# Next image pair's first normalisation and first scores issued in the last block of the channel attention, with ScalarE tables loaded by hand

## The edit

Layer 3's last block of each pair now also carries the next pair's first normalisation: from tile 4 to tile 19 TensorE issues a mean subtraction at one tile and the average of squares at the next. VectorE instead of ScalarE copies and squares; ScalarE takes Ln and Exp strip by strip. The next pair's first queries, keys and scores are issued around the last denominators. The bias is added strip by strip. The first pair gets a prologue, and the last pass prepares a pair that nobody uses, from a repeated load. Tables of ScalarE are loaded by hand: one with both Ln and Exp, one for Gelu.

```diff
+LN_EXP, GELU = "natural_log_exp_and_others", "gelu_and_others"
...
+def norm_step(b, t):
+    return divmod(t - SPREAD - 1, 2) if b == BLOCKS - 1 and SPREAD < t <= SPREAD + 2 * STRIPS else (None, None)
...
+            sp.wait_ge(s_hi, pairs * DUOS * 2)
+            sp.dma_start(x[:, :], xd(pairs - 1)(a["x"])).then_inc(s_x, WAITED)
             store(pairs - 1)
+            sp.wait_ge(s_x, WAITED * (pairs + 1))
...
-                nc.gpsimd.tensor_tensor(x[:, :], x[:, :], vec[:, PB:PB + 1].broadcast_to([128, N]), ALU.add).then_inc(s_xb, 1)
-
                 for s in range(STRIPS):
+                    xs = x[:, s * SC:s * SC + SC]
+                    nc.gpsimd.tensor_tensor(xs, xs, vec[:, PB:PB + 1].broadcast_to([128, SC]), ALU.add).then_inc(s_xb, 1)
...
+            nc.scalar.preload_act_table_set(LN_EXP)
...
+            def rstd_strip(pair, s):
+                act.wait_ge(s_var, pair * 2 * STRIPS + s + 1)
+                cs = slice(s * SC, s * SC + SC)
+                nc.scalar.activation(lv[:, cs], ps[:, 7, 0:SC], ACT.Ln, bias=vec[:, EP:EP + 1]).then_inc(s_ln, 1)
+                act.wait_ge(s_ln, pair * 2 * STRIPS + s + 1)
+                nc.scalar.activation(lv[:, cs], lv[:, cs], ACT.Exp, scale=-0.5).then_inc(s_rstd0, 1)
+            def queries_out(pair, s):
+                act.wait_ge(s_qmm, pair * STRIPS + s + 1)
+                nc.scalar.activation(q[:, :, 0:T], ps[:, 6, 0:SC].rearrange("p (w t) -> p w t", t=T),
+                                     ACT.Identity, bias=vec[:, QB:QB + 1]).then_inc(s_q, 1)
+            def keys_out(pair, s):
+                act.wait_ge(s_kmm, pair * STRIPS + s + 1)
+                for i in range(2):
+                    last = nc.scalar.activation(k[:, i, :, :].rearrange("p w t -> p (w t)"), ps[:, 4 if s else 7, 0:SC],
+                                                ACT.Identity, bias=kb[:, i:i + 1], scale=image[:, i:i + 1])
+                last.then_inc(s_k, 1)
+            for s in range(STRIPS):
+                rstd_strip(0, s)
+            queries_out(0, 0)
+            keys_out(0, 0)
...
-                norm(1)
+                norm()
+                nc.scalar.preload_act_table_set(GELU)
...
+                nc.scalar.preload_act_table_set(LN_EXP)
...
-                nc.scalar.activation(warm[:, 1:2], warm[:, 0:1], ACT.Exp)
...
+                        s, late = norm_step(b, t - 1)
+                        if late == 1:
+                            rstd_strip(pr + 1, s)
                 sums_out(BLOCKS - 1)
+                queries_out(pr + 1, 0)
+                keys_out(pr + 1, 0)
...
+            def center_strip(pair, s):
+                if s >= 1:
+                    pe.wait_ge(s_xc, pair * 2 * STRIPS + s)
+                else:
+                    pe.wait_ge(s_x, pair * WAITED + WAITED)
+                mm(ps[:, 6, 0:SC], center[:, :], x[:, s * SC:s * SC + SC], start=True, stop=True).then_inc(s_ctr, 1)
+            def variance_strip(pair, s):
+                pe.wait_ge(s_sq, pair * 2 * STRIPS + s + 1)
+                if s >= 1:
+                    pe.wait_ge(s_ln, pair * 2 * STRIPS + s)
+                mm(ps[:, 7, 0:SC], mean[:, :], sq[:, s % 2, :], start=True, stop=True).then_inc(s_var, 1)
+            def flat(w):
+                return w[:, :, :, :].rearrange("p h i d -> p (h i d)")
+            def queries(pair, s):
+                pe.wait_ge(s_xn, pair * STRIPS + s + 1)
+                if s >= 1:
+                    pe.wait_ge(s_v, pair * STRIPS + s)
+                else:
+                    pe.wait_ge(s_xc, pair * 2 * STRIPS + STRIPS)
+                mm(ps[:, 6, 0:SC], flat(wq), xc[:, s * SC:s * SC + SC], start=True, stop=True).then_inc(s_qmm, 1)
+            def keys(pair, s):
+                if s >= 2:
+                    pe.wait_ge(s_pt, half_strip(pair, s - 2, 1) + 1)
+                elif s == 0:
+                    pe.wait_ge(s_ln, pair * 2 * STRIPS + STRIPS)
+                mm(ps[:, 4 if s else 7, 0:SC], flat(wk), xc[:, s * SC:s * SC + SC], start=True, stop=True).then_inc(s_kmm, 1)
+            def scores(pair, s, g):
+                if g == 0:
+                    pe.wait_ge(s_q, pair * STRIPS + s + 1)
+                    pe.wait_ge(s_k, pair * STRIPS + s + 1)
+                if s >= 1:
+                    pe.wait_ge(s_sub, half_strip(pair, s - 1, g) + 1)
+                for w in range(WIN):
+                    for h in (2 * g, 2 * g + 1):
+                        r, d = slice(HB * h, HB * h + HB), w // 2
+                        last = mm(ps[TP * (w % 2):TP * (w % 2) + TP, h, d * 2 * T:(d + 1) * 2 * T], q[r, w, :], k[r, :, w, :],
+                                  start=True, stop=True)
+                last.then_inc(s_s, 1)
+            for s in range(STRIPS):
+                center_strip(0, s)
+                variance_strip(0, s)
+            queries(0, 0)
+            keys(0, 0)
+            for g in range(HP):
+                scores(0, 0, g)
...
-                norm(0)
...
+                        s, late = norm_step(b, t)
+                        if late == 1:
+                            variance_strip(pr + 1, s)
+                        if late == 0:
+                            center_strip(pr + 1, s)
...
+                queries(pr + 1, 0)
+                keys(pr + 1, 0)
                 denominators(BLOCKS - 1, SUMS - 1)
+                pe.wait_ge(s_p, (pr + 1) * BLOCKS * TILES)
+                scores(pr + 1, 0, 0)
                 spread_inverse(BLOCKS - 1)
+                scores(pr + 1, 0, 1)
...
+            def centered(pair, s):
+                n1 = pair * 2 * STRIPS + s
+                xs = xc[:, s * SC:s * SC + SC]
+                dve.wait_ge(s_ctr, n1 + 1)
+                v.tensor_copy(xs.rearrange("p (w r c) -> p w r c", r=WS, c=WS),
+                              ps[:, 6, 0:SC].rearrange("p (r w c) -> p w r c", r=WS, c=WS)).then_inc(s_xc, 1)
+                dve.wait_ge(s_xc, n1 + 1)
+                if s >= 2:
+                    dve.wait_ge(s_var, n1 - 1)
+                v.tensor_tensor(sq[:, s % 2, :], xs, xs, ALU.mult).then_inc(s_sq, 1)
+            def normalise(pair, s):
+                cs = slice(s * SC, s * SC + SC)
+                dve.wait_ge(s_rstd0, pair * STRIPS + s + 1)
+                v.tensor_tensor(xc[:, cs], xc[:, cs], lv[:, cs], ALU.mult).then_inc(s_xn, 1)
+            def norm_ahead(pair):
+                for s in range(STRIPS + 2):
+                    if s < STRIPS:
+                        centered(pair, s)
+                    if s >= 2:
+                        normalise(pair, s - 2)
+            norm_ahead(0)
...
-                dve.wait_ge(s_rstd, pr * 4 + 1)
-                dve.wait_ge(s_xb, pr + 1)
-                dve.wait_ge(s_xc, pr * 2 * STRIPS + STRIPS)
-                v.memset(st[:, 15:16], 0.0)
...
-                normalise(0)
-                dve.wait_ge(s_rstd, pr * 4 + 2)
-                normalise(1)
...
-                    if s + 2 < STRIPS:
-                        normalise(s + 2)
...
+                norm_ahead(pr + 1)
                 invert(BLOCKS - 1)
                 finish(BLOCKS - 1)
```

More of the change, by code:

```diff
@@ L224, in program @@
         cmpw, cmpc = sb("cmpw", [128, 2, W]), sb("cmpc", [128, 3, C])
-        hidden, warm = sb("hidden", [64, 1]), sb("warm", [64, 2])
+        hidden = sb("hidden", [64, 1])
         parts, rest = sb("parts", [KP, 3, EC], BF16), sb("rest", [64, 2, EC])
@@ L242, in program @@
         s_ctr, s_sq, s_xc, s_var, s_ln, s_rstd = map(sem, ("centered", "squared", "xc_copied", "var_mm", "logvar", "rstd"))
-        s_xb = sem("x_biased")
+        s_xb, s_rstd0 = sem("x_biased"), sem("rstd_strip")
         s_xn, s_qmm, s_kmm, s_vmm, s_q, s_k, s_v = map(sem, ("xn", "q_mm", "k_mm", "v_mm", "q_out", "k_out", "v_out"))
@@ L313, in program @@
         WEIGHTS_IN = WAITED * len(loads)
-        ZEROED = 19
+        ZEROED = 18
         def xd(pr):
@@ L343, in _ @@
             for t in (wq[:, :, :, :], wk[:, :, :, :], wv[:, :, :, :], wproj[:, :, :], wfc1[:, :, :], wmag[:, :], wph[:, :, :],
-                      wqk[:, :], wv3[:, :], vec[:, :], w1[:, :], w2[:, :], warm[:, :], q[:, :, :], ex[:, :, :, :, :, :],
+                      wqk[:, :], wv3[:, :], vec[:, :], w1[:, :], w2[:, :], q[:, :, :], ex[:, :, :, :, :, :],
                       vh[:, :, :, :, :, :]):
@@ L412, in _, with norm @@
             act.wait_ge(s_setup, 1)
+            def rstd_strip(pair, s):
[18 more added lines that the diff above has]
+            keys_out(0, 0)
             with act.Fori(0, pairs) as pr:
-                def norm(which):
-                    n0 = pr * 2 * STRIPS + which * STRIPS
+                def norm():
+                    n0 = pr * 2 * STRIPS + STRIPS
                     for s in range(STRIPS + 1):
@@ L421, in norm @@
                                 act.wait_ge(s_var, n0 + s - 1)
[L422 to L430, removed]
+                            nc.scalar.activation(sq[:, s % 2, :], ps[:, s % 2, 0:SC], ACT.Square).then_inc(s_sq, 1)
```

(38 more changed lines are left out.)

## The program it belongs to

```python
# layer 0: windows of 7x7 tokens, 4 heads of 16
xw = windows(x)                                   # tokens x 64
xn = (xw - mean(xw)) * rsqrt(var(xw) + 1e-5) * ln1_g + ln1_b
q, k, v = split(xn @ qkv_w + qkv_b)
out = softmax(q @ k.T / 4) @ v @ proj_w + proj_b
xw2 = xw + out
xw3 = xw2 + gelu(layernorm2(xw2) @ fc1_w + fc1_b) @ fc2_w + fc2_b
# layers 1 and 2: per-patch mixing, drop block
# layer 3: attention over the 3136 pixels of an image
energy = (Wq x).T @ (Wk x)
out = (Wv x) @ softmax(energy).T + x
```

## The kernel as it stood

| what | value |
|---|---|
| median time | 9289.78 us |
| profiled execution: its time, its span | 9292.71 us, 9290.9 us |
| PE busy | 8025.6 us (86%) |
| DVE busy | 5575.8 us (60%) |
| ACT busy | 4795.2 us (52%) |
| POOL busy | 3947.2 us (42%) |
| chain that ended last | PE 62%, DVE 15%, issue 13%, ACT 7%, POOL 3% |
| mean granted TensorE clock | 0.929 |

### Profiler output for the unedited kernel

How to read it: one execution, slowest core, us unless ns; L and a number is a source line. 1 busy time by engine, 2 the same in 40 slices (tenths; PEclk the granted TensorE clock), 3 DMA queues, 4 the chain that set the end, 5 groups by cost and what they waited for, 6 DMA issues and landing times.

```text
span 9290.9 us, 264319 instructions
## 1 busy us (share of the span) xinstructions
PE 8025.6 (86%) x105962; PEld 3967.0 (43%) x105962; DVE 5575.8 (60%) x9800; ACT 4795.2 (52%) x6549; POOL 3947.2 (42%) x2198
## 2 busy tenths in 40 slices
PE   5888988889888898888979889798897988979889
PEld 3344443434434344443444434444344443444434
DVE  3756747567475674756747566475665756557465
ACT  4454554545545455454554545545455454554545
POOL 1452534525345253452524426244262443625435
PEclk9898999989999898998989989899898998989989
DMA  0000000000000000000000000000000000000000
GB/s 12 9 9 8 2 9 9 9 8 2 16 2 9 8 2 16 2 9 8 2 16 2 9 8 2 15 2 9 8 2 15 2 9 8 2 15 2 9 1 9
DMA packets 14826, 70.65 MB, mean 8 GB/s; under 512 B 8673, under 2 KB 9409, under 8 KB 9409
## 3 DMA queue, kind: packets, MB, share of 16 engines
q1 hardware_dynamic: 13504, 52.37, 1.5%
HBM read 26.67 MB, written 25.69 MB: 6 GB/s over the span
## 4 chain that ended last, share of the span: by engine, by line
PE 62%; DVE 15%; issue 13%; ACT 7%; POOL 3%; DVEq 0%; ACTq 0%; POOLq 0%
PE ps L835 20%; PE ps L804 11%; PE ps L824 9%; DVE nm L1152 5%; PE ps L846 5%; PE ps L738 2%; PE ps L732 2%; DVE ex L981 2%; DVE nmax L972 2%; ACT k L453 2%; PE ps L667 2%; POOL za L375 2%; PE ps L640 1%; PE ps L770 1%; PE ps L645 1%
## 5 line engine op out<-in xcount | busy, mean ns | idle before, releaser
L1152 DVE TENSOR_REDUCE nm<-ps 128x1 f32<-128x448 f32 x5600 | 3349.7, 622 | 1305.9 <-PE ps L804 1286.5
L395 POOL TENSOR_TENSOR psum<-p 128x896 f32<-128x896 f32 x1344 | 2835.0, 2109 | 2393.7 <-ACT p L579 2381.1
L579 ACT ACTIVATE p<-ps 128x896 f32<-128x896 f32 (+1 forms) x2800 | 2566.2, 917 | 2301.4 <-PE ps L824 2217.8
L835 PE MATMUL ps<-p,vt 128*32 128x448 f32 x22400 | 2722.5, 543 | 9.5 <-ACT acc L586 8.9
L804 PE MATMUL ps<-kst,qst 96*32 96x448 bf16 x21952 | 2182.5, 368 | 229.7 <-DVE nm L1152 189.9
L824 PE MATMUL ps<-qst,kst 99*32 99x448 bf16 x21952 | 1696.3, 355 | 11.7 <-ACT qst L569 11.7
L804 PEld LDWEIGHTS ps<-kst,qst 96*32 96x32 bf16 x21952 | 630.0, 95 | 1507.5 <-DVE nm L1152 956.2
L824 PEld LDWEIGHTS ps<-qst,kst 99*32 99x32 bf16 x21952 | 689.2, 97 | 625.5 <-issue 332.6
L835 PEld LDWEIGHTS ps<-p,vt 128*32 128x32 f32 x22400 | 715.4, 110 | 412.4 <-ACT p L579 101.8
L358 POOL TENSOR_TENSOR ex<-ex,rden 128x784 f32<-128x784 f32 x256 | 414.0, 1639 | 1025.6 <-DVE rden L994 1025.6
L846 PE MATMUL ps<-psum,ones 128*32 128x224 f32 x10752 | 805.0, 352 | 36.9 <-POOL psum L400 36.9
(11 more groups left out here) (187 smaller groups left out, 8251.1 us busy)
## 6 DMA issues: line engine op xcount, KB each, us to landing
x<-in_x SPq DMA_DIRECT2D x16, 1568.0 KB, 6.5
out<-y SPq DMA_DIRECT2D x16, 1568.0 KB, 7.0
vec<-in_qkv_b SPq DMA_DIRECT2D x24, 0.1 KB, 1.5
sel<-in_sel SPq DMA_DIRECT2D x1, 144.0 KB, 2.2
spread<-in_spread SPq DMA_DIRECT2D x1, 128.0 KB, 2.2
wproj<-in_proj_w SPq DMA_DIRECT2D x8, 4.0 KB, 1.6
wfc<-in_fc_w SPq DMA_DIRECT2D x3, 32.0 KB, 1.9
wqk<-in_WqT SPq DMA_DIRECT2D x6, 2.0 KB, 1.9
```

Source lines behind the costliest of these rows:

```text
L395: nc.gpsimd.tensor_tensor(psum2[:, kk % RS, :, :], p[:, 2 * kk % RING, :, :], p[:, (2 * kk + 1) % RING, :, :], ALU.add).then_inc(s_p2s, 1)
L579: nc.scalar.activation(p[0:m, t % RING, :, :], ps[0:m, bank(b, t):bank(b, t) + 2, 0:BQ], ACT.Exp).then_inc(s_p, 1)
L835: last = mm(ps[r:r + 32, 4, 0:BQ], vt[:, t, r:r + 32], p[:, t % RING, r // C, :], start=t == 0, stop=t == TILES - 1)
L1152: v.tensor_reduce(nm2[0:m, g, i, e:e + 1], ps[0:m, 6 + n % 2, 0:EC], X_AXIS, ALU.max).then_inc(s_m, 1)
```

## A guess before measuring

TensorE was taken to set the pace in channel-attention blocks, and nothing for long at the serial pair boundary. 9290 - 159 (boundary) - 41 (tables) - 30 (clock) + 20 (edges) = 9080 us; 8 times in 10 between 9000 and 9170.

## Measured

Slower: a run takes 1.4% more time than it did.

The changed kernel takes 9425.24 us (median of 4 runs, 9403.38 to 9430.97) against 9288.88 us (4 runs): ratio 1.0142, 95% interval 1.0125 to 1.016, so 136 us slower where 210 us less were forecast. The profiled execution spans 9421.1 us against 9290.9 us.

The account below looks back on a forecast made before the run.

Parts of the forecast that it names:

- the last block's term: Last channel-attention block: 16 added matmuls cost 12.8 us, waits on squares 1.2 us, 14 us together; VectorE, GpSimd, ScalarE work free.
- The clock: First two strips after the pair boundary: half of the clock loss regained, estimated 2 us a boundary, 30 us in all.
- the boundary: Pair boundary: of 32.6 serial us, 24.6 go; net of the last block's 14 us, 10.6 us times 15, 159 us.
- The strongest way to the other side: Last block: TensorE's in-order queue stands at every average of squares; 2 us more a strip, 9340 us; slower: chance 0.05.
- The rival's other half: Last block: ScalarE's Ln and Exp delay the attention's exponentials; part of the 9340 us case; slower: chance 0.05.
- The tables: Second normalisation, outside the boundary: two ScalarE table loads of 1.28 us fewer, 2.6 us a pair, 41 us in all.
- The edges: Start and end of the run: slower serial prologue and useless last preparation cost 20 us, including the last block's 14 us.

## Review

### Why the prediction was wrong

**The main cause.** The channel attention works in 7 blocks, and its last block now also carries the next pair's first normalisation. VectorE's square there reads two operands from SBUF, and it stands still while GpSimd adds up two tiles, which also lie in SBUF. It takes 2.2 us instead of 0.57, and TensorE, which has the average of the squares next in its queue, stands still with it, eight times a pair, in a block where TensorE had been busy for 35.1 of 35.8 us. The block grew from 35.84 to 63.71 us. In one pair TensorE stood 12.6 us for the squares (groups between 580 and 1180 us, kernel after):

```profile
L1014 DVE TENSOR_TENSOR sq<-xc 128x392 f32<-128x392 f32 x8 | 17.6, 2199 | 0.3
...
L640 PE MATMUL ps<-sq,c_mean 128*128 128x392 f32 x16 | 7.4, 544 | 12.6 <-DVE sq L1014 12.6
```

With one of the square's operands taken from PSUM and nothing else changed, the kernel took 9196.36 us instead of 9425.24, the square 0.57 us and the block 51.0 instead of 63.7 us. With both operands left in SBUF but GpSimd's sums cut to one column of 448 per image, the square took 0.57 us too, and the kernel 9202.02 us. The Trainium skill, page "SBUF — State Buffer", section "Who interferes with whom", states that a VectorE `tensor_tensor` with both inputs in SBUF contends with GpSimd's reads, and that a VectorE instruction with at most one SBUF input, outside the two-port modes, does not. The Trainium skill, page "SBUF — State Buffer", section "SBUF: two separate sides", states that whoever starts first holds the shared ports for its whole instruction and that the other fully blocks. By that rule the square had to wait out a 2.09 us sum. The traces agree but for a small part: all 128 squares of the loop ended 0.42 us after the sum's end, 0.15 us less than a square alone takes, and with the average one tile later, so did one that started 1.09 us into the sum instead of 0.29.

**The step that failed** is the last block's term: 14 us a block, of which 12.8 for 16 products and 1.2 for waits on the squares, with the sentence that work on VectorE, ScalarE and GpSimd "should cost nothing, since they have slack there". The block grew by 27.9 us (63.71 - 35.84). The products were nearly as forecast, 0.93 us each, 14.9 us for 16; without the collision the block is 15.1 us longer than before (50.97 - 35.84). The waits were 12.6 us, ten times the estimate. The engines do have slack in busy time: in this block of the kernel before VectorE was busy for 2.8 and GpSimd for 26.7 of 35.8 us. But two instructions that hold each other up are not priced by busy shares. Both follow the same turn of the tile loop: the sum had begun 0.30 to 0.37 us before each square, and every square of the loop met one.

**How much of the miss that is.** The profiled execution took 341 us more than the forecast of 9080 (9421.1 - 9080). The last block makes up 222 of them (446 instead of 14 x 16 = 224). The clock, forecast at 30 us gained, and the two stretches that grew instead (20 and 42 us) make up another 92, and the boundary 30 (339 instead of 24.6 x 15 = 369). So the square alone does not explain the whole miss: without the collision the kernel took 9196.36 us, and that still lies above the stated range of 9000 to 9170.

**The strongest way to the other side** was named as TensorE standing for each average until VectorE had copied and squared; at 2 us more a strip it gave 9340 us. This is what happened, 1.6 us a strip beyond the products (12.6 / 8), but any slower time was given a chance of 0.05, since the sum allowed only 0.15 us of waiting a strip (1.2 / 8). The kernel before held a warning that was not followed up, in VectorE's multiplication by the factors, which also reads two operands from SBUF:

```profile
L966 DVE TENSOR_TENSOR xc<-xc,lv x128: 566/984/993, 95.9 to 8794.1; 128x392 f32<-128x392 f32 x128
```

The shapes are equal, and minimum and median are 566 and 984 ns. In that trace 96 of the 128 started while GpSimd multiplied two SBUF tiles, and ended 0.42 us after it, as the squares did. The rival's other half, ScalarE's Ln and Exp delaying the attention's exponentials, did not occur: in the changed kernel's last block TensorE was busy for 51.0 of 63.7 us, and of the 12.7 us in which it stood still, 12.6 were waits for the square.

**The boundary** was nearly right: 24.6 us forecast, 22.8 us measured (32.17 to 9.33 us between the end of the block and the first maxima). At the first boundary, what is left includes 2.52 us in which VectorE waits for nothing that the profile shows, between the last final sum and the first maxima; TensorE has 3.45 us of that kind at the same place. In program order the loop goes back to its beginning there; that this is what takes the time is not shown.

**The tables** were right in kind and in size: 41 us were forecast for the second normalisation. In the changed kernel, normalisation and MLP became 1.9 us shorter in the median pair, and 43 us over the run. The pairs fall into two kinds there: seven without half clock (the granted clock at the lower of its two levels) took 54.03 us, the others, with 3.4 to 6.8 us of half clock, 55.6 to 55.9. So the gain was about 3.5 us in the one kind and about 1.9 in the other, against 2.6 forecast for every pair, and that the total comes so near is in part luck. With the tables alone loaded by hand in the kernel before, which serves both normalisations, the time fell by 53.7 us, 3.4 us a pair, less than the four loads' 5.1 us. The Trainium skill, page "ScalarE: Activation LUTs", section "Table sets: the hidden batching unit", says that one set holds both Ln and Exp; the traces agree, since with it loaded by hand no load stands between them.

**The clock** was wrong: 2 us a boundary were to be gained in the first two strips of the window attention, and the window attention became 1.2 us longer instead. In the kernel before the granted clock is 0.73 between 662 and 678 us and 0.58 between 678 and 696 us. In the kernel after it is full up to 684 us and then 0.68 (windows; the last three columns are the clock, the share of DMA and GB/s):

```profile
672.00:684.00 12.00, 7.87 (x116) 3.83 (x108) 2.80 (x3) 4.17 (x6) 5.31 (x4) 1.00 0.12 45
684.00:700.00 16.00, 8.31 (x140) 5.87 (x140) 8.59 (x11) 5.25 (x8) 3.79 (x3) 0.68 0.18 74
```

A thin stretch of TensorE remains (7.87 us busy in 12), and the lower of the two levels, 1.2 GHz, follows it as before. The first strip's keys product gained: in the timelines it takes 0.82 us, where the kernel before needed 1.51. The second strip's is as slow as the first strip's was before, in the chain of waits of the kernel after:

```profile
693.59 1.32 PE ps L659 x2
```

Over the run the clock did rise, from a mean of 0.929 to 0.938, with about 5 us of half clock or less at each boundary instead of 10 to 19. But the window attention had little to gain from it: in the kernel before it took 78.1 us in pairs with 10.2 us of half clock and in pairs with 15. Of the 1.2 us by which it grew, 1.1 lie between the first maxima of its first strip and those of its second (12.12 us before, 13.20 after), where TensorE starts late, after the 3.45 us named above. Whether the late start or the clock costs them is not shown.

**The edges.** 20 us were set aside for prologue and unused preparation. The prologue cost 4.9 us (101.90 to 106.84), and the last block's 27.9 us, unpaid by a boundary behind it, are in the 446 us above.

What is left open: why three pairs of the profiled execution had a long stretch of half clock (last section), how much of that moves the time of a single run, and what the 2.52 and 3.45 us at the start of a pair are.

### What to carry to other kernels

Before work is moved into a stage "where the engine has slack", look at what runs beside it in each turn of the loop, and where the operands of both lie: a VectorE operation with two SBUF inputs next to a steady GpSimd addition took 2.2 instead of 0.57 us here, and the profile shows that as busy time of VectorE, not as a wait. If an in-order TensorE stands for its result, that is full loss; taking one input from PSUM, or asking for the result one tile later (9177.02 us), each turned a kernel that was 1.4% slower into one that is about 1% faster. Compare minimum and median of equal shapes: a spread of 566 to 984 ns in one line of the kernel before, and of 566 to 2207 ns in one line of the kernel after, was here the sign that another engine was in the way.

### What the runs showed of the hardware

- All 128 squares of the loop that met a sum of GpSimd's ended 0.42 us after it, although alone a square needs 0.57 us. The sums, which had started first, were not slowed: 2109 ns in the mean before and after.
- The other way round it is GpSimd that waits. In the kernel before, 96 of GpSimd's 256 multiplications of exponentials by reciprocals started while VectorE's multiplication by the factors ran, and took 1.84 us; the others took 1.52. In the changed kernel, where VectorE does those multiplications in the last block, all 256 took 1.51 to 1.53 us.
- In the first part of the channel attention the granted clock is at its lower level for a while in every pair. From the first row maxima to the end of block 1 most pairs took 93 to 95 us, with 20 to 27 us of half clock; in pairs 6 to 8 of the profiled execution of the changed kernel it was 58 us of half clock and 105.7 us. Windows over such pairs and an ordinary one, kernel after:

```profile
2606.00:2706.00 100.00, 89.28 (x1066) 35.46 (x1070) 73.68 (x133) 44.84 (x69) 34.33 (x19) 0.86 0.01 2
3186.00:3292.00 106.00, 96.40 (x1006) 37.13 (x998) 70.56 (x127) 42.50 (x66) 32.16 (x18) 0.73 0.01 2
3777.00:3883.00 106.00, 96.38 (x1006) 36.99 (x1006) 70.56 (x128) 42.35 (x67) 32.21 (x18) 0.73 0.01 2
```

  No such pair is in the kernel before, three are in the changed kernel, and one is in each of the four other kernels' profiled executions. Each costs about 10.5 us (105.7 - 95.2). The instructions of this stage are the same in all these kernels; what sets it off is not shown, and no run here was made for it.
